# Three attention layers in one pipeline: another order of the blocks on TensorE, ScalarE and VectorE

## The chip, the cores and the metric

The kernel runs on one core of a Trainium2 chip. Its engines are called by their names in the profile: PE (TensorE), ACT (ScalarE), DVE (VectorE), POOL (GpSimd) and SP (SyncE, which issues the transfers). Each executes its own queue in order, and they meet at semaphores. The metric is the device time of one execution in microseconds; before the change the median of three runs is 3112.98 us (3111.56 to 3114.53).

## The reference

The input x has 32 samples of 256 nodes with 384 features, and adj is a 256 x 256 mask per sample. A graph attention layer of 12 heads comes first (layer norm behind it), and then three layers of this form, with 6 heads of 64:

```
q, k, v = heads(x @ Wq + bq), heads(x @ Wk + bk), heads(x @ Wv + bv)
scores  = q k^T / sqrt(64) + where(adj, 0, -9e15)
ctx     = softmax(scores) v          (heads put side by side)
x       = layernorm(x + ctx @ Wf + bf)
```

The change touches only the three layers. They make 96 passes, one for each sample and layer.

## The kernel before, in words

Products in fp32 accuracy are made as three matmuls on parts: each operand is split into a high part (ACT writes it, `..._hi`) and a low part (DVE writes the rest, `..._lo`). One sample is in flight in three stages at once. A function `slot(cur, nxt, prev)` exists for each engine. It says in which order the engine does its work on three samples: the next (`nxt`: transposes of x, projections), the current (`cur`: scores and softmax, the first products with v), and the one before (`prev`: the last contexts, the output product, layer norm). The order is written by hand, and an engine's queue follows it word for word. Seven pairs of slots are unrolled in a loop that runs twice per layer; one pair stands ahead of it and one behind.

The six heads go in three pairs, c = 0, 1, 2. The blocks of PE in a slot are:

- `transpose_x`: x of nxt, two blocks of three transposes, into the banks a_pj.
- `make_qk` c (qk0, qk1, qk2): 18 matmuls on the 256 columns, and `make_v` t (v0, v1): nine on 384 columns. They too write the two banks a_pj, by turns in the order x0, x1, qk0, v0, qk1, v1, qk2, back0, back1. The bank of a block must have been read before the next but one block writes it.
- `pair_of_scores` c: 12 matmuls into a_s0 and a_s1, one bank per head of the pair.
- `pair_of_transposes` c: 8 transposes of the probabilities into a_pt.
- `pair_of_contexts` c: 8 matmuls with v into a_cx.
- `make_back` t (back0, back1): nine matmuls with Wf, into a_pj.

ACT reads behind PE: `high_xt`, `high_qk`, `copy_v`, `high_ct`, and `even_pt`, which copies the even head's transposed probabilities. It also makes `exp` h for each head. DVE makes the low parts (`low_xt`, `low_qk`, `low_ct`), `odd_pt`, `mask_and_max` h (mask, maximum and the move of the scores from PSUM to logits), `normalise` h (the softmax division), `add_back` and `statistics`. POOL adds the bias, applies the layer norm and makes the mask; the change leaves its queue as it is.

These waits in the code are used below. `copy_v` waits for the contexts of the sample before last in the pipeline, since v has two buffers (for nxt, that is prev): `act.wait_ge(contexts, at(DC, half, u, -DC))`. `mask_and_max` h waits until exp h-2 has read its logits buffer: `held(dve, exped, at(HEADS, half, u, h - 1), passed)`. `make_back` 1 waits until low_qk 2 of nxt has read the bank: `pe.wait_ge(pj_read, split_of(*nxt, QK[2]))`. `pair_of_scores` c waits for the maxima of the pair before.

Of the kernel before, what the change touches and what calls it, by code (L numbers as in the profile page):

```python
# [765 lines left out]
def attention_phase(nc, y, adj, w, b_col, b_row, ident_dram, w_stage, w_loaded):  # L766
# [7 lines left out]
    with ExitStack() as ctx:  # L774
# [201 lines left out]
        def _(act):  # L976
# [34 lines left out]
            def slot(cur, nxt, prev, layers, opening=False, part=None):  # L1011
                cur_layer, nxt_layer, prev_layer = layers
                if prev:
                    even_pt(*prev, 1)
                    exp(*prev, 5)
                    high_ct(*prev, 0, prev_layer)
                if nxt:
                    high_xt(*nxt, 0)
                    high_xt(*nxt, 1)
                if prev:  # L1020
                    high_ct(*prev, 1, prev_layer)

                if nxt:
                    high_qk(*nxt, 0, nxt_layer)
                if cur:
                    exp(*cur, 0)
                if prev:
                    even_pt(*prev, 2)
                if cur:
                    exp(*cur, 1)  # L1030

                if nxt:
                    high_qk(*nxt, 1, nxt_layer)
                    copy_v(*nxt, 0)
                if cur:
                    exp(*cur, 2)
                if prev:
                    high_ct(*prev, 2, prev_layer)
                if cur:
                    exp(*cur, 3)  # L1040
                    exp(*cur, 4)

                if nxt:
                    copy_v(*nxt, 1)
                if cur:
                    even_pt(*cur, 0)
                if nxt:
                    high_qk(*nxt, 2, nxt_layer)

# [7 lines left out]
        def _(dve):  # L1057
# [58 lines left out]
            def slot(cur, nxt, prev, layers, opening=False, part=None):  # L1116
# [4 lines left out]
                if prev:  # L1121
                    odd_pt(*prev, 2)
                    low_ct(*prev, 0, prev_layer)
# [3 lines left out]
                if prev:  # L1127
                    low_ct(*prev, 1, prev_layer)

                if nxt:  # L1130
                    low_qk(*nxt, 0, nxt_layer)
                if cur:
                    normalise(*cur, 0)
                    mask_and_max(*cur, 2)
                    mask_and_max(*cur, 3)
                    normalise(*cur, 1)

                if nxt:
# [21 lines left out]
                if cur:  # L1160
                    normalise(*cur, 5)
# [9 lines left out]
        def _(pe):  # L1171
# [86 lines left out]
            def slot(cur, nxt, prev, layers, opening=False, part=None):  # L1258
                _, nxt_layer, prev_layer = layers
                if nxt:  # L1260
                    transpose_x(*nxt, 0, opening)
                    transpose_x(*nxt, 1, opening)
                if prev:
                    pair_of_contexts(*prev, 1)
                    pair_of_transposes(*prev, 2)

                if nxt:
                    make_qk(*nxt, 0, nxt_layer)
                    make_v(*nxt, 0, nxt_layer)
                if cur:  # L1270
# [85 lines left out]
```

## Time and profile before

| | |
|---|---|
| median of the runs | 3112.98 us |
| profiled execution | 3112.98 us, span 3110.9 us |
| PE busy | 2997.0 us, 96% |
| DVE busy | 2449.5 us, 79% |
| ACT busy | 2075.1 us, 67% |
| POOL busy | 1259.6 us, 40% |
| mean granted PE clock | 0.990 |

The graph attention layer fills about the first 887 us, the three attention layers the rest. In a timeline row the first number is the start from the span's beginning, the second the time from the first start to the last end of the merged instructions; `x8` means eight merged. The distance between the starts of two neighbouring blocks on PE is what a block costs, since matmuls overlap. In brackets stands the idle time of the engine ahead of the row and what ended it.

### The profile page before, as it was taken

Reading aid. Unit: us, or ns where it says so; the run is one execution under the profiler, and the core shown is the slowest. Engines: PE = TensorE matmul, PEld = TensorE weight load, DVE = VectorE, ACT = ScalarE, POOL = GpSimd, SP = SyncE. Lnnn points to the kernel's source line nnn. Section 1 sums busy time; section 2 is a strip of 40 time slices with the busy share of each in tenths; the row PEclk is TensorE's granted clock in tenths of the full one; section 3 lists DMA queues with packets and bytes.
Section 4 is the critical chain, followed back from the end, with each engine's and each line's share of the span. In section 5 each row is a group of like instructions: output and inputs, shape, how many; then the busy total and the mean of one; then the engine's idle time right before and its main releaser. Section 6 shows DMA issues by size and latency. Waiting matters only on the chain. (4 is left out here: it accounts for less than half of the span.)

```text
span 3110.9 us, 79352 instructions
## 1 busy us (share of the span) xinstructions
PE 2997.0 (96%) x23584; PEld 2574.3 (83%) x23584; DVE 2449.5 (79%) x8333; ACT 2075.1 (67%) x6348; POOL 1259.6 (40%) x1206
## 2 busy tenths in 40 slices
PE   7999999999959999999999999999999999999997
PEld 6888788788748888888888888888888888888886
DVE  5888888888848787777878778778787877778786
ACT  6999999999935556555555555555555565555554
POOL 2666666666634232232325323223232323323233
PEclk9999999999979999999999999999999999999999
DMA  2111111111021111111111111111111111111110
GB/s 79 35 35 34 36 35 35 36 34 35 23 73 34 35 40 40 35 45 34 45 35 65 45 34 45 35 35 45 35 45 34 40 40 36 44 35 40 39 40 26
DMA packets 107188, 123.96 MB, mean 40 GB/s; under 512 B 39680, under 2 KB 106240, under 8 KB 106240
## 3 DMA queue, kind: packets, MB, share of 16 engines
q1 hardware_dynamic: 106752, 118.67, 12.0%
q8 instruction: 210, 3.44, 0.4%
q14 instruction: 226, 1.85, 0.2%
HBM read 68.31 MB, written 50.33 MB: 38 GB/s over the span
## 5 line engine op out<-in xcount | busy, mean ns | idle before, releaser
L936 POOL TENSOR_TENSOR a_residual<-a_x,a_br 128x384 f32<-128x384 f32 x192 | 190.7, 1013 | 1424.7 <-DVE a_mix L1106 1409.9
L997 ACT ACTIVATE a_probs<-a_logits,a_nmax 128x256 f32<-128x256 f32 x1152 | 572.9, 502 | 32.8 <-DVE a_nmax L1078 32.8
L990 ACT ACTIVATE a_qk_hi<-a_pj,a_bc 128x256 fp32r<-128x256 f32 x576 | 241.9, 471 | 497.3 <-PE a_pj L98 497.3
L96 PE MATMUL a_pj<-a_xt_hi,a_w_lo 128*128 128x256 f32 x1728 | 505.4, 292 | 6.6 <-DVE a_xt_lo L1063 6.2
L97 PE MATMUL a_pj<-a_xt_lo,a_w_hi 128*128 128x256 f32 x1728 | 487.6, 282 | 0.0
L98 PE MATMUL a_pj<-a_xt_hi,a_w_hi 128*128 128x256 f32 x1728 | 487.4, 282 | 0.0
L1068 DVE SCALAR_TENSOR_TENSOR a_qk_lo<-a_pj,a_bc,a_qk_hi 128x256 fp32r<-128x256 f32 x576 | 252.3, 479 | 247.2 <-ACT a_qk_hi L990 240.9
L1078 DVE CUSTOM_DVE_ANT_0 a_logits<-a_s,a_mask 128x256 f32<-128x256 f32 x1152 | 432.1, 419 | 7.0 <-PE a_s L1230 2.3
L1099 DVE TENSOR_SCALAR a_probs<-a_probs,a_recs 128x256 f32<-128x256 f32 x1152 | 416.5, 403 | 20.5
L356 ACT ACTIVATE g_exps<-g_v,g_nmax 128x256 f32<-128x256 f32 x768 | 386.1, 520 | 2.5
L96 PEld LDWEIGHTS a_pj<-a_xt_hi,a_w_lo 128*128 128x128 f32 x1728 | 327.4, 189 | 20.5 <-issue 7.2
L97 PEld LDWEIGHTS a_pj<-a_xt_lo,a_w_hi 128*128 128x128 f32 x1728 | 328.5, 190 | 0.3 <-issue 0.3
L98 PEld LDWEIGHTS a_pj<-a_xt_hi,a_w_hi 128*128 128x128 f32 x1728 | 328.2, 190 | 0.0
L1242 PEld LDWEIGHTS a_pt<-a_ident,a_probs 128*128 128x128 f32 x2304 | 256.4, 142 | 84.3 <-DVE a_probs L1099 40.8
L949 POOL TENSOR_SCALAR a_out<-a_mix,a_mv,a_rstd 128x384 f32<-128x384 f32 x192 | 316.8, 1658 | 19.8 <-issue 11.1
L1009 ACT ACTIVATE a_ct_hi<-a_cx,a_bc 128x256 fp32r<-128x256 f32 x288 | 135.6, 471 | 278.7 <-PE a_cx L1254 278.7
L1242 PE MATMUL a_pt<-a_ident,a_probs 128*128 128x128 f32 x2304 | 313.3, 279 | 4.8 <-DVE a_probs L1099 3.8
L1254 PE MATMUL a_cx<-a_pt_copy,a_v 128*64 128x256 f32 x2304 | 314.1, 394 | 1.3 <-DVE a_ct_lo L1090 1.3
L529 DVE CUSTOM_DVE_ANT_0 g_v<-g_z,g_v 128x256 f32<-128x256 f32 x768 | 282.0, 417 | 40.3 <-ACT g_v L350 39.1
L1086 DVE COPY a_pt_copy<-a_pt 128x512 f32<-128x512 f32 x288 | 198.5, 689 | 64.4 <-PE a_pt L1242 60.6
L1004 ACT ACTIVATE a_pt_copy<-a_pt 128x512 f32<-128x512 f32 x288 | 169.5, 589 | 112.1 <-PE a_pt L1242 112.0
L350 ACT ACTIVATE g_v<-g_z 128x512 f32<-128x512 f32 x384 | 218.5, 606 | 6.4 <-PE g_z L666 6.3
(118 smaller groups left out, 7804.9 us busy)
## 6 DMA issues: line engine op xcount, KB each, us to landing
a_x<-y SPq DMA_DIRECT2D x96, 384.0 KB, 3.1
y<-a_out SPq DMA_DIRECT2D x96, 384.0 KB, 2.5
g_x<-x SPq DMA_DIRECT2D x32, 384.0 KB, 3.1
y<-g_out SPq DMA_DIRECT2D x32, 384.0 KB, 2.5
w_stage<-att_w SPq DMA_DIRECT2D x3, 2304.0 KB, 11.1
a_adj<-adj SPq DMA_DIRECT2D x96, 64.0 KB, 2.9
g_adj<-adj SPq DMA_DIRECT2D x32, 64.0 KB, 2.9
g_w_stage<-gat_w SPq DMA_DIRECT2D x1, 1152.0 KB, 5.7
```

Of the source, the lines that this page charges most:

```text
L96: pe.matmul(out, a[1], b[0], start=first, stop=False)
L97: pe.matmul(out, a[0], b[1], start=False, stop=False)
L98: return pe.matmul(out, a[0], b[0], start=False, stop=last)
L356: last = act.activation(exps[:, h % 4, t, :], v_sb[:, h % 3, t, :], ACT.Exp, scale=-1.0, bias=nmax[:, u, h, t:t + 1], accum_out=sums[:, u, ...
L529: last = dve.tensor_tensor_reduce(out=v_sb[:, h % 3, t, :], in0=z_ps[h % 2][:, t, :], in1=v_sb[:, h % 3, t, :], scale=-1.0, scalar=BIG, op ...
L949: pool.tensor_scalar(out_sb[u][:, t, :], mix[:, t, :], mv[:, t, 0:1], rstd[:, t:t + 1], ALU.subtract, ALU.mult).then_inc(ln_done, 1)
L997: last = act.activation(probs[:, (HEADS * u + h) % 4, t, :], logits[:, h % 2, t, :], ACT.Exp, scale=-1.0, bias=nmax[:, u, h, t:t + 1], acc ...
L1068: last = dve.scalar_tensor_tensor(qk_lo[u][:, c, m, :], bank(u, f"qk{c}")[:, m * N:(m + 1) * N], bc[:, layer, m, c:c + 1], f32(qk_hi[u][:, ...
L1078: last = dve.tensor_tensor_reduce(out=logits[:, h % 2, t, :], in0=s_ps[h % 2][:, t, :], in1=mask[u][:, t, :], scale=-HEAD_DIM ** -0.5, sca ...
L1099: last = dve.tensor_scalar(probs[:, (HEADS * u + h) % 4, t, :], probs[:, (HEADS * u + h) % 4, t, :], recs[:, u, h, t:t + 1], None, ALU.mult)
L1242: last = pe.transpose(pt_ps[h % 2][:, kt, t * P:(t + 1) * P], probs[:, i, t, kt * P:(kt + 1) * P], ident[:, :])
L1254: last = pe.matmul(cx_ps[(DC * u + c) % 2][rows_of(s), 0:N], v_sb[u][:, kt, h * HEAD_DIM:(h + 1) * HEAD_DIM], pt_sb[:, pt_slot(u, h), kt, ...
```

## The change

The order of the blocks within a slot is changed on PE, ACT and DVE. Scores pair 0 is made at the start of the slot in which its sample is current, not at the end of the slot before. Transposes pair 1 comes last in the slot, with its copies (`even_pt` 1, `odd_pt` 1), `exp` 5, `high_ct` 0 and `low_ct` 0 ahead of the slot's end. back0 and back1 stand side by side. v1 goes ahead of scores pair 2. `pair_of_scores` waits for the low parts only at c = 0, and then for all three pairs.

```diff
--- before.py
+++ after.py
@@ -1010,42 +1010,42 @@
 
             def slot(cur, nxt, prev, layers, opening=False, part=None):
                 cur_layer, nxt_layer, prev_layer = layers
-                if prev:
-                    even_pt(*prev, 1)
-                    exp(*prev, 5)
-                    high_ct(*prev, 0, prev_layer)
                 if nxt:
                     high_xt(*nxt, 0)
                     high_xt(*nxt, 1)
+                if cur:
+                    exp(*cur, 0)
+                if prev:
+                    even_pt(*prev, 2)
+                if nxt:
+                    high_qk(*nxt, 0, nxt_layer)
+                if cur:
+                    exp(*cur, 1)
                 if prev:
                     high_ct(*prev, 1, prev_layer)
-
-                if nxt:
-                    high_qk(*nxt, 0, nxt_layer)
-                if cur:
-                    exp(*cur, 0)
-                if prev:
-                    even_pt(*prev, 2)
-                if cur:
-                    exp(*cur, 1)
-
+                if nxt:
+                    copy_v(*nxt, 0)
+
+                if cur:
+                    exp(*cur, 2)
                 if nxt:
                     high_qk(*nxt, 1, nxt_layer)
-                    copy_v(*nxt, 0)
-                if cur:
-                    exp(*cur, 2)
+                if cur:
+                    exp(*cur, 3)
+                    even_pt(*cur, 0)
                 if prev:
                     high_ct(*prev, 2, prev_layer)
-                if cur:
-                    exp(*cur, 3)
+                if nxt:
+                    copy_v(*nxt, 1)
+
+                if cur:
                     exp(*cur, 4)
-
-                if nxt:
-                    copy_v(*nxt, 1)
-                if cur:
-                    even_pt(*cur, 0)
                 if nxt:
                     high_qk(*nxt, 2, nxt_layer)
+                if cur:
+                    exp(*cur, 5)
+                    high_ct(*cur, 0, cur_layer)
+                    even_pt(*cur, 1)
 
             act.wait_ge(w_loaded, 16)
             for m in range(4):
@@ -1118,47 +1118,48 @@
                 if nxt:
                     low_xt(*nxt, 0)
                     low_xt(*nxt, 1)
-                if prev:
-                    odd_pt(*prev, 2)
-                    low_ct(*prev, 0, prev_layer)
                 if cur:
                     mask_and_max(*cur, 0)
                     mask_and_max(*cur, 1)
                 if prev:
+                    odd_pt(*prev, 2)
+                if cur:
+                    normalise(*cur, 0)
+                if nxt:
+                    low_qk(*nxt, 0, nxt_layer)
+                if cur:
+                    normalise(*cur, 1)
+                if prev:
                     low_ct(*prev, 1, prev_layer)
 
-                if nxt:
-                    low_qk(*nxt, 0, nxt_layer)
-                if cur:
-                    normalise(*cur, 0)
+                if cur:
                     mask_and_max(*cur, 2)
                     mask_and_max(*cur, 3)
-                    normalise(*cur, 1)
-
+                    normalise(*cur, 2)
                 if nxt:
                     low_qk(*nxt, 1, nxt_layer)
-                if prev:
-                    low_ct(*prev, 2, prev_layer)
-                if cur:
-                    mask_and_max(*cur, 4)
-                    normalise(*cur, 2)
+                if cur:
                     odd_pt(*cur, 0)
                     normalise(*cur, 3)
-
+                if prev:
+                    low_ct(*prev, 2, prev_layer)
+
+                if cur:
+                    mask_and_max(*cur, 4)
+                    mask_and_max(*cur, 5)
+                    normalise(*cur, 4)
                 if nxt:
                     low_qk(*nxt, 2, nxt_layer)
-                if cur:
-                    mask_and_max(*cur, 5)
-                    odd_pt(*cur, 1)
                 if prev:
                     add_back(*prev, 0)
                 if cur:
-                    normalise(*cur, 4)
+                    normalise(*cur, 5)
                 if prev:
                     add_back(*prev, 1)
                     statistics(*prev)
                 if cur:
-                    normalise(*cur, 5)
+                    odd_pt(*cur, 1)
+                    low_ct(*cur, 0, cur_layer)
 
             dve.wait_ge(w_loaded, 16)
             for m in range(4):
@@ -1221,7 +1222,8 @@
             def pair_of_scores(half, u, c):
 
 
-                pe.wait_ge(pj_read, split_of(half, u, QK[c]))
+                if c == 0:
+                    pe.wait_ge(pj_read, split_of(half, u, QK[2]))
                 pe.wait_ge(maxed, at(HEADS, half, u, 2 * c))
                 q, k = [[part[u][:, c, m, :] for part in (qk_hi, qk_lo)] for m in (Q, K)]
                 for t in range(NT):
@@ -1260,37 +1262,36 @@
                 if nxt:
                     transpose_x(*nxt, 0, opening)
                     transpose_x(*nxt, 1, opening)
+                if cur:
+                    pair_of_scores(*cur, 0)
                 if prev:
                     pair_of_contexts(*prev, 1)
                     pair_of_transposes(*prev, 2)
-
                 if nxt:
                     make_qk(*nxt, 0, nxt_layer)
                     make_v(*nxt, 0, nxt_layer)
+
                 if cur:
                     pair_of_scores(*cur, 1)
                 if nxt:
                     make_qk(*nxt, 1, nxt_layer)
-
                 if prev:
                     pair_of_contexts(*prev, 2)
                 if cur:
                     pair_of_transposes(*cur, 0)
+                if nxt:
+                    make_v(*nxt, 1, nxt_layer)
+
+                if cur:
                     pair_of_scores(*cur, 2)
                 if nxt:
-                    make_v(*nxt, 1, nxt_layer)
                     make_qk(*nxt, 2, nxt_layer)
-
                 if prev:
                     make_back(*prev, 0, nxt, prev_layer)
-                if cur:
+                    make_back(*prev, 1, nxt, prev_layer)
+                if cur:
+                    pair_of_contexts(*cur, 0)
                     pair_of_transposes(*cur, 1)
-                if prev:
-                    make_back(*prev, 1, nxt, prev_layer)
-                if nxt:
-                    pair_of_scores(*nxt, 0)
-                if cur:
-                    pair_of_contexts(*cur, 0)
 
             start(pe, pj_made, back_made, scores, transposed, contexts)
             pe.wait_ge(ident_loaded, 16)
```

What this makes of the queues is shown at three places. ACT, ordinary slot, from `high_qk` 1 on. L990 is `high_qk`, L981 `copy_v`, L997 `exp`, L1009 `high_ct`; a_v0 is a v buffer of nxt. Before:

```order
L990 ACTIVATE a_qk_hi0<-a_pj0,a_bc 128x256 [waits a_pj_made]
L990 ACTIVATE a_qk_hi0<-a_pj0,a_bc 128x256
L979 REGISTER_ALU
L980 ISA [waits a_pj_made]
L981 ACTIVATE a_v0<-a_pj1 128x384 [waits a_contexts]
L994 REGISTER_ALU
L997 ACTIVATE a_probs,a_sums<-a_logits,a_nmax 128x256 [waits a_transposed,a_maxed]
L997 ACTIVATE a_probs,a_sums<-a_logits,a_nmax 128x256
L1007 REGISTER_ALU
L1009 ACTIVATE a_ct_hi0<-a_cx0,a_bc 128x256 [waits a_back_made,a_contexts]
```

After, from `high_ct` 1 on:

```order
L1007 REGISTER_ALU
L1008 ISA [waits a_contexts]
L1009 ACTIVATE a_ct_hi0<-a_cx1,a_bc 128x256 [waits a_back_made]
L979 REGISTER_ALU
L980 ISA [waits a_pj_made]
L981 ACTIVATE a_v0<-a_pj1 128x384 [waits a_contexts]
L994 REGISTER_ALU
L997 ACTIVATE a_probs,a_sums<-a_logits,a_nmax 128x256 [waits a_transposed,a_maxed]
L997 ACTIVATE a_probs,a_sums<-a_logits,a_nmax 128x256
L988 REGISTER_ALU
L990 ACTIVATE a_qk_hi0<-a_pj0,a_bc 128x256 [waits a_pj_made]
L990 ACTIVATE a_qk_hi0<-a_pj0,a_bc 128x256
```

`copy_v` 0, with its wait for a_contexts, has moved from behind `high_qk` 1 to ahead of `exp` 2, and `high_qk` 1 now follows that `exp`.

DVE, the same slot, around `low_qk` 2 (L1068). L1086 is `odd_pt`, L1096 and L1099 `normalise`, L1078 `mask_and_max`, L1106 `add_back`. Before:

```order
L1085 ISA [waits a_transposed]
L1086 COPY a_pt_copy<-a_pt1 128x512 [waits a_contexts]
L1096 RECIPROCAL a_recs<-a_sums 128x2 [waits a_exped]
L1099 TENSOR_SCALAR a_probs<-a_probs,a_recs 128x256 [waits a_inverted]
L1099 TENSOR_SCALAR a_probs<-a_probs,a_recs 128x256
L1066 REGISTER_ALU
L1068 SCALAR_TENSOR_TENSOR a_qk_lo1<-a_pj1,a_bc,a_qk_hi1 128x256 [waits a_pj_hi]
L1068 SCALAR_TENSOR_TENSOR a_qk_lo1<-a_pj1,a_bc,a_qk_hi1 128x256
L1075 REGISTER_ALU
```

After:

```order
L1078 ISA a_logits,a_nmax<-a_s1,a_mask0 128x256 [waits a_scores,a_exped]
L1078 ISA a_nmax 128x1
L1078 ISA a_logits,a_nmax<-a_s1,a_mask0 128x256
L1078 ISA a_nmax 128x1
L1096 RECIPROCAL a_recs<-a_sums 128x2 [waits a_exped]
L1099 TENSOR_SCALAR a_probs<-a_probs,a_recs 128x256 [waits a_inverted]
L1099 TENSOR_SCALAR a_probs<-a_probs,a_recs 128x256
L1066 REGISTER_ALU
L1068 SCALAR_TENSOR_TENSOR a_qk_lo1<-a_pj1,a_bc,a_qk_hi1 128x256 [waits a_pj_hi]
L1068 SCALAR_TENSOR_TENSOR a_qk_lo1<-a_pj1,a_bc,a_qk_hi1 128x256
L1105 REGISTER_ALU [waits a_ln_done,a_x_biased]
L1106 TENSOR_TENSOR a_mix<-a_pj0,a_residual1 128x384 [waits a_back_made]
```

`low_qk` 2 came behind `normalise` 3; now `mask_and_max` 4 and 5 and `normalise` 4 stand ahead of it. `normalise` 4 waits for `exp` 4 (a_exped), which waits for `mask_and_max` 4.

PE after the change, back0 and the first matmul of back1 (L96 to L98; PE's lines are one or two higher in the changed file, so L1210 and L1212 were L1209 and L1211):

```order
L1210 REGISTER_ALU [waits a_ct_split]
L96 MATMUL a_pj1<-a_w_hi0,a_ct_lo0 128x384 [waits a_v_read]
L97 MATMUL a_pj1<-a_w_lo0,a_ct_hi0 128x384
L98 MATMUL a_pj1<-a_w_hi0,a_ct_hi0 128x384
L96 MATMUL a_pj1<-a_w_hi0,a_ct_lo0 128x384
L97 MATMUL a_pj1<-a_w_lo0,a_ct_hi0 128x384
L98 MATMUL a_pj1<-a_w_hi0,a_ct_hi0 128x384
L96 MATMUL a_pj1<-a_w_hi0,a_ct_lo0 128x384
L97 MATMUL a_pj1<-a_w_lo0,a_ct_hi0 128x384
L98 MATMUL a_pj1<-a_w_hi0,a_ct_hi0 128x384
L1212 REGISTER_ALU
L96 MATMUL a_pj0<-a_w_hi0,a_ct_lo0 128x384 [waits a_pj_read]
```

Before, the eight transposes of pair 1 stood between the last L98 of back0 and the first L96 of back1. That L96 waits for a_pj_read in both kernels.

## Rows read from the trace of the kernel before

**Rows 1.** Windows: time, busy us of PE, PEld, DVE, ACT, POOL; clock, DMA share, GB/s.

```profile
1002.03:3051.34 2049.31, 2038.20 (x16203) 1766.96 (x16201) 1622.43 (x5580) 1175.25 (x3600) 645.35 (x639) 1.00 0.13 40
...
2347.32:2369.91 22.59, 22.59 (x183) 19.60 (x181) 18.01 (x63) 13.12 (x40) 7.00 (x8) 1.00 0.13 39
```

**Rows 2.** Timeline of PE, one ordinary slot: start, us, instruction.

```profile
2349.13 1.10 PE L1242 MATMUL a_pt<-a_ident,a_probs 128*128 128x128 f32 x8
...
2349.99 0.36 PE L96 MATMUL a_pj<-a_xt_hi,a_w_lo 128*128 128x256 f32 x1
...
2357.11 1.08 PE L1254 MATMUL a_cx<-a_pt_copy,a_v 128*64 128x256 f32 x8
...
2358.12 1.09 PE L1242 MATMUL a_pt<-a_ident,a_probs 128*128 128x128 f32 x8
...
2359.15 0.39 PE L1230 MATMUL a_s<-a_qk_hi,a_qk_lo 64*128 64x256 f32 x2
...
2360.06 0.45 PE L96 MATMUL a_pj<-a_w_hi,a_xt_lo 128*128 128x384 f32 x1
...
2361.76 0.28 PE L96 MATMUL a_pj<-a_xt_hi,a_w_lo 128*128 128x256 f32 x1
...
2363.89 0.33 PE L96 MATMUL a_pj<-a_w_hi,a_ct_lo 128*128 128x384 f32 x1
...
2365.45 1.03 PE L1242 MATMUL a_pt<-a_ident,a_probs 128*128 128x128 f32 x8
...
2366.24 0.42 PE L96 MATMUL a_pj<-a_w_hi,a_ct_lo 128*128 128x384 f32 x1
...
2367.99 0.39 PE L1230 MATMUL a_s<-a_qk_hi,a_qk_lo 64*128 64x256 f32 x2
```

**Rows 3.** Timeline of ACT, the same slot.

```profile
2358.30 0.50 ACT L981 ACTIVATE a_v<-a_pj 128x384 f32<-128x384 f32 x1 [0.24 <-PE a_cx L1254]
...
2358.69 0.50 ACT L997 ACTIVATE a_probs<-a_logits,a_nmax 128x256 f32<-128x256 f32 x1
...
2359.67 0.46 ACT L1009 ACTIVATE a_ct_hi<-a_cx,a_bc 128x256 fp32r<-128x256 f32 x1
...
2361.37 0.51 ACT L997 ACTIVATE a_probs<-a_logits,a_nmax 128x256 f32<-128x256 f32 x1 [0.26 <-DVE a_nmax L1078]
...
2364.09 0.84 ACT L990 ACTIVATE a_qk_hi<-a_pj,a_bc 128x256 fp32r<-128x256 f32 x2 [0.76 <-PE a_pj L98]
```

**Rows 4.** Timeline of DVE, the same slot.

```profile
2360.16 0.48 DVE L1090 SCALAR_TENSOR_TENSOR a_ct_lo<-a_cx,a_bc,a_ct_hi 128x256 fp32r<-128x256 f32 x1 [1.20 <-ACT a_ct_hi L1009]
...
2360.57 0.41 DVE L1078 CUSTOM_DVE_ANT_0 a_logits<-a_s,a_mask 128x256 f32<-128x256 f32 x1
...
2361.25 0.16 DVE L1096 RECIPROCAL a_recs<-a_sums 128x2 f32<-128x2 f32 x1
...
2361.98 0.68 DVE L1086 COPY a_pt_copy<-a_pt 128x512 f32<-128x512 f32 x1
...
2362.58 0.15 DVE L1096 RECIPROCAL a_recs<-a_sums 128x2 f32<-128x2 f32 x1
...
2364.97 0.87 DVE L1068 SCALAR_TENSOR_TENSOR a_qk_lo<-a_pj,a_bc,a_qk_hi 128x256 fp32r<-128x256 f32 x2 [1.58 <-ACT a_qk_hi L990]
...
2365.76 0.41 DVE L1078 CUSTOM_DVE_ANT_0 a_logits<-a_s,a_mask 128x256 f32<-128x256 f32 x1
```

**Rows 5.** Waits of the whole run: us in total, times, longest us.

```profile
ACT a_v L981 <- PE a_cx L1254: 17.9, 94, 0.2
```

**Rows 6.** Timeline of DVE and PE around 1683.

```profile
1683.28 0.55 DVE L1106 TENSOR_TENSOR a_mix<-a_pj,a_residual 128x384 f32<-128x384 f32 x1
...
1683.88 0.55 PE L1180 MATMUL a_pj<-a_ident,a_x 128*128 128x128 f32 x3 [0.86 <-DVE a_mix L1106]
```

**Rows 7.** Timeline of PE behind two loop boundaries.

```profile
1298.00 0.87 PE L1180 MATMUL a_pj<-a_ident,a_x 128*128 128x128 f32 x6 [2.19 <-issue]
...
2030.34 1.98 PE L1254 MATMUL a_cx<-a_pt_copy,a_v 128*64 128x256 f32 x8
```

More of the change, by code:

```diff
@@ L1019, in slot @@
                     high_xt(*nxt, 1)
-                if prev:
-                    high_ct(*prev, 1, prev_layer)
-                if nxt:
-                    high_qk(*nxt, 0, nxt_layer)
                 if cur:
@@ L1028, in slot @@
                     even_pt(*prev, 2)
+                if nxt:
+                    high_qk(*nxt, 0, nxt_layer)
                 if cur:
                     exp(*cur, 1)
+                if prev:
+                    high_ct(*prev, 1, prev_layer)
                 if nxt:
-                    high_qk(*nxt, 1, nxt_layer)
                     copy_v(*nxt, 0)
@@ L1036, in slot @@
                     exp(*cur, 2)
+                if nxt:
+                    high_qk(*nxt, 1, nxt_layer)
+                if cur:
+                    exp(*cur, 3)
+                    even_pt(*cur, 0)
                 if prev:
                     high_ct(*prev, 2, prev_layer)
-                if cur:
-                    exp(*cur, 3)
-                    exp(*cur, 4)
                 if nxt:
@@ L1045, in slot @@
                 if cur:
-                    even_pt(*cur, 0)
+                    exp(*cur, 4)
                 if nxt:
                     high_qk(*nxt, 2, nxt_layer)
+                if cur:
+                    exp(*cur, 5)
+                    high_ct(*cur, 0, cur_layer)
+                    even_pt(*cur, 1)
             act.wait_ge(w_loaded, 16)
@@ L1127, in slot @@
                 if prev:
-                    low_ct(*prev, 1, prev_layer)
+                    odd_pt(*prev, 2)
+                if cur:
+                    normalise(*cur, 0)
                 if nxt:
@@ L1132, in slot @@
                 if cur:
-                    normalise(*cur, 0)
+                    normalise(*cur, 1)
+                if prev:
+                    low_ct(*prev, 1, prev_layer)
+                if cur:
                     mask_and_max(*cur, 2)
                     mask_and_max(*cur, 3)
-                    normalise(*cur, 1)
+                    normalise(*cur, 2)
                 if nxt:
                     low_qk(*nxt, 1, nxt_layer)
+                if cur:
+                    odd_pt(*cur, 0)
+                    normalise(*cur, 3)
                 if prev:
@@ L1143, in slot @@
                     mask_and_max(*cur, 4)
-                    normalise(*cur, 2)
-                    odd_pt(*cur, 0)
-                    normalise(*cur, 3)
+                    mask_and_max(*cur, 5)
+                    normalise(*cur, 4)
                 if nxt:
                     low_qk(*nxt, 2, nxt_layer)
-                if cur:
-                    mask_and_max(*cur, 5)
-                    odd_pt(*cur, 1)
                 if prev:
@@ L1285, in slot @@
                     make_back(*prev, 0, nxt, prev_layer)
-                if cur:
-                    pair_of_transposes(*cur, 1)
-                if prev:
                     make_back(*prev, 1, nxt, prev_layer)
-                if nxt:
-                    pair_of_scores(*nxt, 0)
                 if cur:
                     pair_of_contexts(*cur, 0)
+                    pair_of_transposes(*cur, 1)
             start(pe, pj_made, back_made, scores, transposed, contexts)
```

## The prediction, made before the changed kernel ran

> **What bounds the kernel now.** Read the windows first. In the 2049.31 us from 1002.03 to 3051.34 PE is busy 2038.20 us, and the slot from 2347.32 to 2369.91 shows 22.59 us of PE in 22.59 us, at clock 1.00 [rows 1]. Such a slot is one pass of the attention pipeline (transposes of the next sample, its projections, the scores of the current one, the output product of the one before). 90 slots of 22.59 us would fill 2033.1 us of that stretch; the other 16.2 us lie at the loop's boundaries. So in an ordinary slot nothing waits on PE: the order of its blocks is free, and every wait of ACT or DVE is covered. The change can win only what block boundaries cost PE, and loses whatever a new wait puts in front of PE.
>
> The starts of the PE blocks in that slot [rows 2] give their lengths (each to the next block's start): contexts 2357.11 to 2358.12, 1.01 us; eight transposes of cur pair 0, 1.03; scores pair 2, 0.91; v1, 1.70; qk2, 2.13; back0, 1.56; transposes of cur pair 1, 0.79; back1, 1.75. The rows of ACT and DVE in the same slot [rows 3, 4] show who is behind whom.
>
> Three dependencies matter. They stand in the code and are the same in both kernels. (a) copy_v of the next sample waits until the contexts pair 2 of prev are made, since both use the same v buffer. The waits show that this one is real and so far nearly free: ACT waited 94 times, 17.9 us in all, never over 0.2 us [rows 5]. (b) logits has two buffers, so mask_and_max of head h waits for exp of head h-2. (c) back1 writes the PSUM bank that held qk2, so it waits for low_qk of pair 2.
>
> **The change part by part.** *PE's own time.* No matmul is added or removed. Boundaries change. Transposes of cur pair 0 now stand between contexts and products, as those of prev pair 2 do (2349.13 to 2349.99, 0.86): -0.17. v1 now stands between transposes and scores, as back1 did: 1.75, +0.05. qk2 now follows scores and pays that entry, which I take at 0.09 (v1 behind scores takes 0.14 more than back0, nine products too, behind products). back1 is no longer cut by transposes: 1.59 (back0's 1.56 and 0.03 for going into contexts) against 1.75, -0.16. Transposes of cur pair 1 now come behind contexts and before the next x transposes, which I put at +0.14 less 0.05 for the latter (bounds 0 and 0.24, since the three groups of eight take 0.79 to 1.03). Scores pair 0 only moves. Sum -0.17+0.05+0.09-0.16+0.09 = -0.10; bounds -0.2 and 0. The slot without waits is 22.49 us.
>
> *The wait that ends last.* On ACT, copy_v 0 stood behind high_qk 1; now it stands ahead of exp 2 and high_qk 1, right behind exp 1 and high_ct 1. ACT comes to it early and stands there: behind qk0's end it has only high_qk 0, exp 1 and high_ct 1 to do, while PE makes v0, scores 1 and all of qk1 before these contexts. Everything behind it in the queue (exp 2, high_qk 1, exp 3, even_pt 0, ...) starts from the contexts pair 2 of prev, and with it DVE, whose normalise 2 waits for exp 2 and stands ahead of low_qk 1. From there I add starts, with C = start of contexts pair 2 of prev (2357.11 in the old slot):
>
> copy_v starts at C+1.19 (2358.30). exp 2 at +0.39 (2358.69): C+1.58. high_qk 1 one exp later, +0.98 (2358.69 to 2359.67): C+2.56. low_qk 1 on DVE starts 0.88 after high_qk (2364.09 to 2364.97): C+3.44; normalise 2 fits in the meantime. Then DVE is back to back: low_qk 1 takes 0.79 (2364.97 to 2365.76), odd_pt 0 0.60 (2361.98 to 2362.58), normalise 3 0.73 (2361.25 to 2361.98, exp 3 is done by then), low_ct 2 0.41 (2360.16 to 2360.57). mask_and_max 4 thus starts at C+3.44+0.79+0.60+0.73+0.41 = C+5.97. exp 4 starts 0.80 behind it (2360.57 to 2361.37): C+6.77. It stands ahead of high_qk 2 on ACT, which starts 0.98 later: C+7.75. low_qk 2 starts 0.88 later and takes 0.87: done at C+9.50. PE goes 0.05 after such a release (a_mix ends at 1683.28+0.55 = 1683.83, PE's transpose starts at 1683.88 [rows 6]): C+9.55.
>
> PE itself reaches back1 at C + contexts 1.01 + transposes 0.86 + v1 1.75 + scores 0.91 + qk2 2.22 + back0 1.56 = C+8.31. It waits 1.24 us; in other slots copy_v starts at C+1.13, which makes it 1.18. I take 1.2. Queued behind back1 on PE are contexts 0 and transposes 1 of cur and then the whole next slot; ACT's high_ct 0 and even_pt 1 and DVE's add_back 1 and statistics wait for them, and all move as one, so nothing wins the stall back. Before, the same low_qk 2 ended at 2364.97+0.87 = 2365.84 and back1 started at 2366.24: 0.40 in hand, given by transposes 1 (0.79) between back0 and back1, and by an ACT that was idle when qk2 ended.
>
> *Covers that hold.* copy_v 0 is done at C+1.69, v1 now wants it at C+1.87: 0.2 in hand, where it had 1.3 or more. low_qk 1 is done at C+4.31, qk2 now wants it at C+4.53: 0.2 in hand. Contexts 1 of prev wants even_pt 1 and odd_pt 1, whose transposes now end the slot before; x transposes (0.75) and scores (0.91) lie between, against about 1.3 for the DVE copy, 0.3 or more in hand. low_xt gains room: scores and contexts now both lie ahead of qk0. The first half of the slot stays PE's.
>
> *Sum.* A slot costs -0.10+1.2 = +1.10 us; 94 slots have next, current and previous samples: +103 us. The first two slots and the last two have no such chain; scores moved by one slot there cancel, within 2 us. The boundary losses (16.2 us) I leave as they are, with +5 as upper bound, since ACT's last work now ends with the slot and its refill is less covered. The profiled execution took 3112.98 us with a span of 3110.9, so 2.1 lie around the span, and it is also the median of the runs. 3112.98 + 103 = 3216; I say 3215.
>
> **The rivals.** *Only back1's cover is lost (0.13).* If the copy_v wait delays nothing, high_qk 2 starts as soon as qk2 is done, as before: low_qk 2 ends 2365.84-2363.89 = 1.95 behind qk2's end, and back0 gives 1.56: 0.44 with the release. The slot is +0.34, the kernel +32: 3145. For it: in the rows before, ACT was free each time. Against: the DVE list above has no hole from C+3.44 on.
>
> *No wait at all, faster (0.07).* The place is again back1. If DVE and ACT find 1.2 us in the chain of 9.5 (say exp 4 starts so early that high_qk 2 goes at qk2's end, and low_qk 2 takes less than back0), only the -0.10 stays: -9 us, 3104. It decides from low_qk 2 done within 1.5 us of qk2's end, where every row shows 1.95; the full -0.2 would make it 3094.
>
> *More waits (0.13).* v1 and qk2 each have 0.2 in hand, and the loop's boundaries bare ACT's refill. A wait at v1 or qk2 does not add to back1's, which comes from the other engines, but an ACT or DVE instruction 0.05 slower, times six of them, does: +0.3 a slot, +28, and +5 at the boundaries: 3248.
>
> *PE's clock falls (0.02).* Behind a loop boundary at which PE had stood idle more than once, contexts took 1.98 us (2030.34) for the 1.08 of the ordinary slot, while behind a single idle of 2.19 us (1298.00) six transposes took their usual 0.87 [rows 2, 7]. If each 1.2 us wait brought the lower level, 1.2 GHz, for contexts and two groups of transposes, a slot would lose 2.5 us more: 3450. The Trainium skill, "TensorE: Matmul & The Clock Gate", section "A second HAM failure mode: psum-queue depth-cycling", tells of a kernel whose short idles between groups of matmuls made the clock swing between its two levels. By that rule 3450 would be the number; the 2.19 us row speaks against it, so it stays at 0.02.
>
> *The change doesn't act.* The order on each engine does change in every slot; it could only be without effect by the second rival.
>
> **How the numbers follow.** The forecast has 0.65, the others as given. The time is that of the forecast, 3215, with its own range 3200 to 3232 (copy_v's start by 0.06, PE's boundaries by 0.1 per slot). The range for 8 in 10 goes down to the lost-cover case, 3145, and up to part of the case of more waits, 3240. No change that a measurement can tell is within 0.2%, 6 us: 3107 to 3119. Faster: 0.06, the no-wait rival; same: 0.03, its edge and waits that eat just the -0.10; slower: 0.91.
>
> **What would show it.** Right: an ordinary slot of 23.6 to 23.8 us; one idle of PE in it, before back1, some 1.2 us, ended by DVE's a_qk_lo; ACT waiting 3 to 4 us at a_v for PE's a_cx in some 94 slots; DVE idle ahead of normalise 2; transposes of pair 0 at 0.86; clock 1.00. Wrong: a slot under 22.6, or 23.0 with high_qk 2 released by PE and not by exp 4; a wait at v1 or qk2; loop boundaries that cost much more or less than 16 us.

## The result: a wait of 1.14 us in every slot, 3.4% slower

The changed kernel takes 3219.81 us (median of four runs, 3218.68 to 3220.22) against 3113.76 of the kernel before on the same chips: a ratio of 1.0339, 95% interval 1.0321 to 1.0357. Its profiled execution has a span of 3217.9 us, 107.0 more than before.

The windows of the changed kernel, the steady stretch and one ordinary slot in it (columns as in [rows 1]):

```profile
1001.94:3157.88 2155.94, 2057.71 (x16203) 1752.87 (x16201) 1586.28 (x5581) 1160.93 (x3600) 631.26 (x639) 1.00 0.12 38
...
2346.99:2370.76 23.77, 22.79 (x182) 19.43 (x181) 17.60 (x62) 12.90 (x41) 6.84 (x8) 1.00 0.12 38
```

The slot has grown from 22.59 to 23.77 us, and PE is no longer busy throughout: 22.79 of 23.77. The clock is 1.00 as before. Over 90 slots that is 90 x 1.18 = 106.2 us, nearly all of the 107.0. What the stretch holds beyond 90 ordinary slots is 16 us, as before, so the loop's boundaries have no part in it, and what lies outside the stretch adds less than 1 us.

The waits of the whole changed kernel (us in total, times, longest us):

```profile
ACT a_v L981 <- PE a_cx L1256: 342.9, 94, 3.7
...
DVE a_recs L1096 <- ACT a_probs L997: 315.3, 193, 3.0
...
PE a_pj L96 <- DVE a_qk_lo L1068: 95.7, 96, 2.6
```

The first answers to [rows 5]: ACT still waits 94 times for the contexts ahead of `copy_v`, but 3.6 us each time where it was at most 0.2. The last is new: PE waits 96 times for `low_qk`, about 1 us each. Now one slot, first PE (columns as in [rows 2]):

```profile
2357.60 1.08 PE L1256 MATMUL a_cx<-a_pt_copy,a_v 128*64 128x256 f32 x8
...
2358.62 1.09 PE L1244 MATMUL a_pt<-a_ident,a_probs 128*128 128x128 f32 x8
...
2359.47 0.42 PE L96 MATMUL a_pj<-a_w_hi,a_xt_lo 128*128 128x384 f32 x1
...
2361.23 0.39 PE L1232 MATMUL a_s<-a_qk_hi,a_qk_lo 64*128 64x256 f32 x2
...
2362.13 0.38 PE L96 MATMUL a_pj<-a_xt_hi,a_w_lo 128*128 128x256 f32 x1
...
2364.35 0.34 PE L96 MATMUL a_pj<-a_w_hi,a_ct_lo 128*128 128x384 f32 x1
...
2367.05 0.44 PE L96 MATMUL a_pj<-a_w_hi,a_ct_lo 128*128 128x384 f32 x1 [0.98 <-DVE a_qk_lo L1068]
...
2368.81 1.08 PE L1256 MATMUL a_cx<-a_pt_copy,a_v 128*64 128x256 f32 x8
```

The contexts pair 2 of prev start at 2357.60, which is the C of the prediction. back0 starts at 2364.35 (C+6.75), and back1 would be due 1.56 later, as in [rows 2], at 2365.91 or C+8.31. It starts at 2367.05, C+9.45. The bracket shows 0.98 of idle, because it counts from the modelled end of back0's last matmul; from start to start the wait is 1.14. Next ACT, from `copy_v` on:

```profile
2358.74 0.49 ACT L981 ACTIVATE a_v<-a_pj 128x384 f32<-128x384 f32 x1 [3.64 <-PE a_cx L1256]
...
2359.12 0.50 ACT L997 ACTIVATE a_probs<-a_logits,a_nmax 128x256 f32<-128x256 f32 x1
...
2360.11 0.82 ACT L990 ACTIVATE a_qk_hi<-a_pj,a_bc 128x256 fp32r<-128x256 f32 x2
...
2364.27 0.51 ACT L997 ACTIVATE a_probs<-a_logits,a_nmax 128x256 f32<-128x256 f32 x1 [1.13 <-DVE a_nmax L1078]
...
2365.27 0.81 ACT L990 ACTIVATE a_qk_hi<-a_pj,a_bc 128x256 fp32r<-128x256 f32 x2
```

`copy_v` 0 (2358.74), `exp` 2, `high_qk` 1 (2360.11), then `exp` 4, which has waited 1.13 us for the maxima (2364.27), and right behind it `high_qk` 2 (2365.27), without any idle of its own, though qk2 was done when back0 began at 2364.35. And DVE:

```profile
2360.24 0.17 DVE L1096 RECIPROCAL a_recs<-a_sums 128x2 f32<-128x2 f32 x1 [2.89 <-ACT a_probs L997]
...
2360.97 0.87 DVE L1068 SCALAR_TENSOR_TENSOR a_qk_lo<-a_pj,a_bc,a_qk_hi 128x256 fp32r<-128x256 f32 x2
...
2361.76 0.68 DVE L1086 COPY a_pt_copy<-a_pt 128x512 f32<-128x512 f32 x1
...
2362.35 0.15 DVE L1096 RECIPROCAL a_recs<-a_sums 128x2 f32<-128x2 f32 x1
...
2363.07 0.48 DVE L1090 SCALAR_TENSOR_TENSOR a_ct_lo<-a_cx,a_bc,a_ct_hi 128x256 fp32r<-128x256 f32 x1
...
2363.47 0.41 DVE L1078 CUSTOM_DVE_ANT_0 a_logits<-a_s,a_mask 128x256 f32<-128x256 f32 x1
...
2365.39 0.17 DVE L1096 RECIPROCAL a_recs<-a_sums 128x2 f32<-128x2 f32 x1 [0.47 <-ACT a_probs L997]
...
2366.12 0.87 DVE L1068 SCALAR_TENSOR_TENSOR a_qk_lo<-a_pj,a_bc,a_qk_hi 128x256 fp32r<-128x256 f32 x2
...
2366.91 0.55 DVE L1106 TENSOR_TENSOR a_mix<-a_pj,a_residual 128x384 f32<-128x384 f32 x1
```

Before 2360.24 DVE stood idle for 2.89 us, waiting for `exp` 2. From there it works without a hole through `normalise` 2, `low_qk` 1, `odd_pt` 0, `normalise` 3, `low_ct` 2 and the mask blocks (from 2363.47); it waits 0.47 us for `exp` 4 (2365.39) and ends `low_qk` 2 at 2366.12+0.87 = 2366.99. PE goes at 2367.05. The reader is to see that DVE is busy only 17.6 of 23.8 us here. `low_qk` 2 is late because the list ahead of it starts late and has to be gone through first, not because a slot holds too much work for DVE.

Two paths lead from `exp` 4 to `low_qk` 2, and they arrive together. Over ACT, `high_qk` 2 ends at 2365.27+0.81 = 2366.08; over DVE, `normalise` 4 begins at 2365.39, and `low_qk` 2 follows it at 2366.12 without idle time. The prediction added up the first path only.

### The profile page after: what moved, and what is told of

It is laid out like the page before. It is cut to its first block and busy times, and to the rows that moved or that the text cites. A ratio compares the mean times of both kernels' runs of the same rounds, so it can differ in the third digit from the quotient of the medians.

```text
span 3217.9 us, 79478 instructions
## 1 busy us (share of the span) xinstructions
PE 3016.1 (94%) x23584; PEld 2560.1 (80%) x23584; DVE 2411.9 (75%) x8333; ACT 2059.6 (64%) x6348; POOL 1244.2 (39%) x1206
## 3 DMA queue, kind: packets, MB, share of 16 engines
q8 instruction: 210, 3.44, 0.4%
## 5 line engine op out<-in xcount | busy, mean ns | idle before, releaser
L997 ACT ACTIVATE a_probs<-a_logits,a_nmax 128x256 f32<-128x256 f32 x1152 | 573.9, 502 | 274.4 <-DVE a_nmax L1078 274.0
L96 PE MATMUL a_pj<-a_xt_hi,a_w_lo 128*128 128x256 f32 x1728 | 513.4, 297 | 4.5 <-DVE a_xt_lo L1063 3.7
L98 PE MATMUL a_pj<-a_xt_hi,a_w_hi 128*128 128x256 f32 x1728 | 484.2, 280 | 0.0
L1078 DVE CUSTOM_DVE_ANT_0 a_logits<-a_s,a_mask 128x256 f32<-128x256 f32 x1152 | 416.8, 417 | 4.2 <-PE a_s L1232 3.3
L1099 DVE TENSOR_SCALAR a_probs<-a_probs,a_recs 128x256 f32<-128x256 f32 x1152 | 393.6, 384 | 20.3
L96 PEld LDWEIGHTS a_pj<-a_xt_hi,a_w_lo 128*128 128x128 f32 x1728 | 325.9, 189 | 31.6 <-issue 4.3
L1068 DVE SCALAR_TENSOR_TENSOR a_qk_lo<-a_pj,a_bc,a_qk_hi 128x256 fp32r<-128x256 f32 x576 | 251.2, 478 | 132.1 <-ACT a_qk_hi L990 132.1
L1244 PEld LDWEIGHTS a_pt<-a_ident,a_probs 128*128 128x128 f32 x2304 | 248.7, 142 | 111.6 <-issue 110.8
L1096 DVE RECIPROCAL a_recs<-a_sums 128x2 f32<-128x2 f32 x576 | 92.2, 160 | 324.5 <-ACT a_probs L997 315.3
L98 PEld LDWEIGHTS a_pj<-a_xt_hi,a_w_hi 128*128 128x128 f32 x1728 | 326.3, 189 | 0.0
L990 ACT ACTIVATE a_qk_hi<-a_pj,a_bc 128x256 fp32r<-128x256 f32 x576 | 237.7, 463 | 136.2 <-PE a_pj L98 136.2
L1009 ACT ACTIVATE a_ct_hi<-a_cx,a_bc 128x256 fp32r<-128x256 f32 x288 | 135.4, 470 | 285.8 <-PE a_cx L1256 285.8
L981 ACT ACTIVATE a_v<-a_pj 128x384 f32<-128x384 f32 x192 | 95.0, 495 | 344.7 <-PE a_cx L1256 342.9
L96 PE MATMUL a_pj<-a_w_hi,a_ct_lo 128*128 128x384 f32 x576 | 205.1, 356 | 98.1 <-DVE a_qk_lo L1068 95.0
```

The costliest lines, as they stand in the source:

```text
L96: pe.matmul(out, a[1], b[0], start=first, stop=False)
L98: return pe.matmul(out, a[0], b[0], start=False, stop=last)
L997: last = act.activation(probs[:, (HEADS * u + h) % 4, t, :], logits[:, h % 2, t, :], ACT.Exp, scale=-1.0, bias=nmax[:, u, h, t:t + 1], acc ...
L1068: last = dve.scalar_tensor_tensor(qk_lo[u][:, c, m, :], bank(u, f"qk{c}")[:, m * N:(m + 1) * N], bc[:, layer, m, c:c + 1], f32(qk_hi[u][:, ...
L1078: last = dve.tensor_tensor_reduce(out=logits[:, h % 2, t, :], in0=s_ps[h % 2][:, t, :], in1=mask[u][:, t, :], scale=-HEAD_DIM ** -0.5, sca ...
L1099: last = dve.tensor_scalar(probs[:, (HEADS * u + h) % 4, t, :], probs[:, (HEADS * u + h) % 4, t, :], recs[:, u, h, t:t + 1], None, ALU.mult)
```

## The experiments

Each was timed against the kernel before on the same chip; the ratio is to that kernel, with its 95% interval in brackets. Slot lengths are those of the ordinary slots in the profile, from x transposes to x transposes. The changed kernel has 23.77 us, the one before 22.59.

### copy_v 0 back behind high_qk 1

```diff
-                if nxt:
-                    copy_v(*nxt, 0)
                 if cur:
                     exp(*cur, 2)
                 if nxt:
                     high_qk(*nxt, 1, nxt_layer)
+                    copy_v(*nxt, 0)
```

> The changed kernel with one move on ScalarE undone: copy_v 0 stands behind high_qk 1 again, not ahead of exp 2. Theory (the chain starts at copy_v's wait for the contexts): exp 2 and high_qk 1 no longer wait for contexts pair 2 of prev, exp 4 is done before qk2 ends, and only back1's lost cover is left: low_qk 2 ends 1.95 us behind qk2's end for back0's 1.56, a wait of about 0.44 us instead of 1.14. Slot 23.77 - 0.70 = 23.07, time 3219.8 - 94 x 0.70 = 3154. Rival (the place of copy_v is harmless, DVE's own length from normalise 2 to low_qk 2 makes the wait): 3220, slot 23.77. Rival (copy_v is all of it): slot 22.6, 3114.

Measured: 3163.33 us, ratio 1.0152 (1.0135 to 1.0169), slot 23.07. The waits of this kernel:

```profile
ACT a_v L981 <- PE a_cx L1255: 9.5, 49, 0.2
...
PE a_pj L96 <- DVE a_qk_lo L1067: 28.3, 94, 2.2
```

And PE, the starts of back0 and back1 in one slot:

```profile
2354.79 0.34 PE L96 MATMUL a_pj<-a_w_hi,a_ct_lo 128*128 128x384 f32 x1
...
2356.79 0.44 PE L96 MATMUL a_pj<-a_w_hi,a_ct_lo 128*128 128x384 f32 x1 [0.28 <-DVE a_qk_lo L1067]
```

The contexts hold ACT for 9.5 us in all at a_v instead of 342.9, and 0.3 us of idle is left in the brackets ahead of each back1. From start to start it is 2.00 us for the 1.56 of a back0 without a wait, so the wait is the expected 0.44. The slot is the expected one to the hundredth, so more than half of the loss came through copy_v and the rest through something else. The total is 9 us above the expectation: the opening (the first slots of the attention layers) took 5 us longer than in the changed kernel and the loop's boundaries 4 us. That part was not foreseen and was not studied.

### Transposes pair 1 back between back0 and back1

```diff
                 if prev:
                     make_back(*prev, 0, nxt, prev_layer)
+                if cur:
+                    pair_of_transposes(*cur, 1)
+                if prev:
                     make_back(*prev, 1, nxt, prev_layer)
                 if cur:
                     pair_of_contexts(*cur, 0)
-                    pair_of_transposes(*cur, 1)
```

> The changed kernel with transposes pair 1 put back between back0 and back1 on TensorE; the orders of ScalarE and VectorE as changed. Theory: low_qk 2 still ends 9.4 us behind the start of contexts pair 2, but back1 is due 0.79 later, so the wait shrinks from 1.14 to 0.35. The transposes themselves take 0.79 for 0.93, the x transposes 0.80 for 0.75. Slot 23.77 - 0.79 - 0.09 = 22.89, time 3220 - 94 x 0.88 = 3137. Rival (the cover alone is the cause, copy_v costs nothing): slot 22.5, 3105. Rival (what costs is the late transposes pair 1 as such, its copies late for contexts pair 1): the wait before contexts pair 1 would vanish with it; the profile after has none there.

Measured: 3136.96 us, ratio 1.0070 (1.0053 to 1.0087), slot 22.92.

```profile
ACT a_v L981 <- PE a_cx L1256: 343.5, 94, 3.7
...
PEld a_pj L96 <- DVE a_qk_lo L1068: 39.6, 98, 1.9
...
PE a_pj L96 <- DVE a_qk_lo L1068: 6.7, 14, 1.7
```

PE, transposes pair 1 and the first matmul of back1 in one slot:

```profile
2355.16 1.03 PE L1244 MATMUL a_pt<-a_ident,a_probs 128*128 128x128 f32 x8
...
2356.31 0.45 PE L96 MATMUL a_pj<-a_w_hi,a_ct_lo 128*128 128x384 f32 x1
```

ACT waits at a_v as long as in the changed kernel (343.5 us), and yet most of the loss is gone. The table of waits shows little of what is left (6.7 us before matmuls, 39.6 before weight loads), because the modelled ends of the transposes fill the time. From start to start the transposes take 1.15 us here and 0.79 in [rows 2], a wait of 0.36 in the slot, as expected. The same late chain now meets a back1 that is due 0.79 us later. Neither edit alone explains the wait of 1.14; the chain sets when `low_qk` 2 ends, and the block order sets when that is missed.

### Both back

The two diffs above together; everything else of the change stays.

> Both undone: copy_v 0 behind high_qk 1 and transposes pair 1 between back0 and back1; all else of the change stays (scores pair 0 at the slot's start, v1 ahead of scores pair 2, exp 5 and its followers within the slot). Theory: 0.79 of cover against 0.44 needed, no wait left on TensorE; slot about 22.55 (22.46 of blocks, back1 0.17 dearer behind transposes, 0.14 less for the transposes, 0.05 more for the x transposes), time 3219.8 - 94 x 1.22 = 3105 to 3109, just ahead of the kernel before (22.59). Rival (a third cause is left in the rest of the change): above 3119.

Measured: 3101.13 us, ratio 0.9955 (0.9939 to 0.9972), slot 22.547.

```profile
ACT a_v L981 <- PE a_cx L1255: 15.8, 88, 0.2
...
PE a_pj L96 <- DVE a_qk_lo L1067: 1.8, 1, 1.8
```

No steady wait is left ahead of back1, and the slot is the sum of PE's blocks. The kernel is faster than the one before, and by more than expected. A second timing of the same kernel in five rounds:

> The same kernel as the run with both undone (copy_v 0 behind high_qk 1, transposes pair 1 between back0 and back1), timed in five rounds: does its gain hold. Expected 3101, ratio 0.995 to 0.997, slot 22.547, boundaries near 8 us. If the boundaries differ by more than 5 us in this profile, their part is chance between executions and the steady part is the slot's 4 us alone.

Measured: 3099.23 us, ratio 0.9947 (0.9934 to 0.9961). The gain holds, some 14 to 16 us. The slot gives 90 x 0.047 = 4 us, and the boundaries of the loop lose 8.2 and 9.2 us in the two profiles where the kernel before loses 15.9; some 3 us more lie in the opening. PE at the start of the loop's second pass in the second layer, in the second of these profiles:

```profile
2019.07 0.87 PE L1180 MATMUL a_pj<-a_ident,a_x 128*128 128x128 f32 x6 [0.90 <-issue]
...
2022.38 1.08 PE L1255 MATMUL a_cx<-a_pt_copy,a_v 128*64 128x256 f32 x6 [0.96 <-issue]
```

It stood idle for 0.90 and 0.96 us here, and the granted clock stayed at 1.00. The kernel before at the same boundary:

```profile
2026.41 0.56 PE L1180 MATMUL a_pj<-a_ident,a_x 128*128 128x128 f32 x3 [1.78 <-issue]
...
2029.52 0.90 PE L1180 MATMUL a_pj<-a_ident,a_x 128*128 128x128 f32 x3 [2.54 <-issue]
```

It stood idle for 1.78 and 2.54 us, and from 2028 to 2032 its granted clock was 0.50; its contexts took 1.98 us [rows 7]. The mean granted clock of the whole execution is 0.993 here and 0.990 there.

### Where that gain comes from: scores pair 0 alone

The kernel before, with this edit on TensorE:

```diff
                     transpose_x(*nxt, 1, opening)
+                if cur:
+                    pair_of_scores(*cur, 0)
                 if prev:
                     pair_of_contexts(*prev, 1)
...
-                if nxt:
-                    pair_of_scores(*nxt, 0)
                 if cur:
                     pair_of_contexts(*cur, 0)
```

> The kernel before with one part of the change alone: on TensorE scores pair 0 goes to the start of the slot in which its sample is current; the other engines keep their orders. It asks where the kernel with copy_v and transposes put back (3101 us) gets its 13 us: 4 of them lie in the slot (22.547 for 22.594), some 3 in the opening, some 8 at the loop's boundaries (8 us lost there instead of 16). Theory A (moving scores pair 0 lets TensorE stand shorter at a boundary, where transposes of x are no longer followed by contexts at once): boundaries lose 8 to 10, slot 22.5 to 22.6, time 3102 to 3106. Theory B (it is the rest of the change, the queues of ScalarE and VectorE that end with the slot): boundaries lose 16, time 3110 to 3115. The shift of the scores costs nothing in the slot by either.

Measured: 3109.83 us (3105.57 to 3117.00 in 11 runs), ratio 0.9981 (0.9971 to 0.9990), slot 22.59. The boundaries of the profiled execution lose 17.4 us. The move of the scores alone brings 0.2%, not the 0.5% of the kernel with both undone, and its profile speaks for theory B, while its median lies at B's edge. The profiled execution took 3114.18 us, 4 us more than the median, so what the boundaries lose in a typical execution of this kernel is not shown. Which other part of the change shortens the stops at the boundaries stays open.

### Contexts pair 0 between back0 and back1

On top of copy_v 0 put back:

```diff
                 if prev:
                     make_back(*prev, 0, nxt, prev_layer)
+                if cur:
+                    pair_of_contexts(*cur, 0)
+                if prev:
                     make_back(*prev, 1, nxt, prev_layer)
                 if cur:
-                    pair_of_contexts(*cur, 0)
                     pair_of_transposes(*cur, 1)
```

> copy_v 0 behind high_qk 1, and contexts pair 0 of cur between back0 and back1 on TensorE, transposes pair 1 last in the slot. Theory: contexts give 1.01 us of cover against 0.44 needed, so no wait, and transposes pair 1 stay next to the x transposes. Slot 22.4 to 22.6, time 3095 to 3114. Rival (the wait before back1 is not for low_qk 2's lateness but for a fixed distance of the two bank turns): a wait stays and the slot is over 22.8, over 3130.

Measured: 3132.17 us, ratio 1.0052 (1.0035 to 1.0068), slot 22.77 to 22.83. PE, the starts of back0, contexts pair 0 and back1:

```profile
2356.16 0.34 PE L96 MATMUL a_pj<-a_w_hi,a_ct_lo 128*128 128x384 f32 x1
...
2357.81 1.08 PE L1255 MATMUL a_cx<-a_pt_copy,a_v 128*64 128x256 f32 x8
...
2358.83 0.45 PE L96 MATMUL a_pj<-a_w_hi,a_ct_lo 128*128 128x384 f32 x1
```

back1 starts 1.02 us behind the contexts, which is what contexts take, so the wait at back1 is gone, as the theory wants. The time is not: it is that of the rival, but its cause is a new wait that stands elsewhere. PE in the next slot, scores pair 0 and contexts pair 1 of prev:

```profile
2362.12 0.39 PE L1231 MATMUL a_s<-a_qk_hi,a_qk_lo 64*128 64x256 f32 x2
...
2363.25 1.08 PE L1255 MATMUL a_cx<-a_pt_copy,a_v 128*64 128x256 f32 x8 [0.15 <-issue]
```

Scores take 0.91 when nothing waits; here contexts start 1.13 behind them. DVE at that moment:

```profile
2361.18 1.01 DVE L1110 BATCH_NORM_STATS2 a_stats<-a_mix 128x6 f32<-128x384 f32 x2
...
2362.46 0.69 DVE L1085 COPY a_pt_copy<-a_pt 128x512 f32<-128x512 f32 x1
```

`odd_pt` 1 starts only at 2362.46, behind `statistics`, and lasts 0.69: to 2363.15, and contexts pair 1 need it. back1 now ends later against transposes pair 1, and `statistics` with it. The expectation had looked at back1's cover and not at that of the next wait in line. The repair, `odd_pt` 1 ahead of `statistics`:

```diff
                     add_back(*prev, 1)
-                    statistics(*prev)
                 if cur:
                     odd_pt(*cur, 1)
+                if prev:
+                    statistics(*prev)
+                if cur:
                     low_ct(*cur, 0, cur_layer)
```

> The run with contexts pair 0 between back0 and back1 (3132 us) with one more move on VectorE: odd_pt 1 goes ahead of statistics. In that run contexts pair 1 waited 0.22 us for odd_pt 1, which stood behind statistics. Theory: that wait goes, slot 22.80 to 22.60, time 3132 - 94 x 0.2 = 3113; low_xt 1 ends about 0.4 us later and may cost 0.1 at qk0, then 3122. Rival (the 0.22 us are a matter of TensorE's block order): 3132.

Measured: 3120.56 us, ratio 1.0018 (1.0009 to 1.0028), most slots 22.64 to 22.73. The wait of contexts pair 1 is gone (0.91 from scores to contexts again). Part of it came back ahead of qk0, where a delay was feared: transposes pair 2 take 0.93 to qk0's start in the median of the slots, for 0.85 in the run before. It gains 12 of 19 us.

### exp 4 behind high_qk 2

In the changed kernel, with copy_v where the change put it. First the edit on ScalarE, then the one on VectorE:

```diff
-                if cur:
-                    exp(*cur, 4)
                 if nxt:
                     high_qk(*nxt, 2, nxt_layer)
                 if cur:
+                    exp(*cur, 4)
                     exp(*cur, 5)
...
                     mask_and_max(*cur, 5)
-                    normalise(*cur, 4)
                 if nxt:
                     low_qk(*nxt, 2, nxt_layer)
+                if cur:
+                    normalise(*cur, 4)
```

> The changed kernel with one link of the chain cut and copy_v left where the change put it: on ScalarE exp 4 goes behind high_qk 2, on VectorE normalise 4 behind low_qk 2. Theory (low_qk 2 is late because exp 4 stands ahead of high_qk 2 and itself waits for mask_and_max 4, at the end of VectorE's list): high_qk 2 now goes 0.2 us behind qk2's end, VectorE is through with mask_and_max 5 by 7.24 us behind the start of contexts pair 2, low_qk 2 ends at 8.70 there and TensorE waits 0.44 instead of 1.14. Slot 23.07, time 3154, or 3163 if the loop's boundaries lose as in the run with copy_v back. Rival (VectorE's total work behind the contexts is the limit, whatever its order): the wait stays over 1 us, 3220.

Measured: 3160.28 us, ratio 1.0151 (1.0134 to 1.0168), slot 23.07.

```profile
ACT a_v L981 <- PE a_cx L1256: 342.9, 94, 3.7
...
PE a_pj L96 <- DVE a_qk_lo L1067: 28.5, 98, 1.2
```

And ACT, `high_qk` 2 in one slot:

```profile
2372.05 0.84 ACT L990 ACTIVATE a_qk_hi<-a_pj,a_bc 128x256 fp32r<-128x256 f32 x2 [1.42 <-PE a_pj L98]
```

ACT waits as long at a_v as in the changed kernel, 342.9 us, and the loss falls to the same slot as with copy_v put back. `high_qk` 2 now waits for PE's qk2, no longer for `exp` 4: the chain is cut at its other end. A slot holds the same work for DVE as before the edit, so DVE's total was not the limit. The edit takes `exp` 4 out of ACT's path and `normalise` 4 out of DVE's at once, so it does not tell which of the two paths held `low_qk` 2. The time lies between the two expected ones; the boundaries lose 16 us, as in the changed kernel, and the opening takes 4 us longer than there.

### copy_v early, in the kernel before

On ScalarE:

```diff
                 if nxt:
-                    high_qk(*nxt, 1, nxt_layer)
                     copy_v(*nxt, 0)
+                    high_qk(*nxt, 1, nxt_layer)
```

> The kernel before with one part of the change alone: on ScalarE copy_v 0 goes ahead of high_qk 1 (behind exp 1). Theory (a late start of the chain costs only where the cover is short): high_qk 1 starts at 1.58 us behind the start of contexts pair 2 instead of 0.11, and exp 2 at 2.3 instead of 1.58; the list behind it ends with copy_v 1 and even_pt 0 by 6.9 us, and qk2's end is at 6.78, so high_qk 2 is not late, and transposes pair 1 still cover low_qk 2: slot 22.59, time 3114, within 5 us. Rival (copy_v ahead of high_qk 1 costs in itself): slot over 22.9, 3145 or more.

Measured: 3111.40 us, ratio 0.9989 (0.9979 to 0.9998), slot 22.593.

```profile
ACT a_v L981 <- PE a_cx L1254: 240.2, 94, 2.8
...
PE a_pj L96 <- DVE a_qk_lo L1068: 0.5, 2, 0.3
```

ACT now waits 240.2 us at a_v instead of 17.9, and the kernel is not slower. A wait of 2.6 us per slot on ACT costs nothing as long as what is behind it reaches PE in time.

## Why the prediction held, and the step that missed

*The bound* was read right: PE-bound slots, in which a new wait ahead of PE adds its whole length. The kernel took 3219.81 us for the forecast 3215.

*The chain* held link by link. Behind C, predicted and measured: copy_v 1.19 and 1.14, exp 2 1.58 and 1.52, high_qk 1 2.56 and 2.51, low_qk 1 3.44 and 3.37, mask_and_max 4 5.97 and 5.87, exp 4 6.77 and 6.67, high_qk 2 7.75 and 7.67, low_qk 2's end 9.50 and 9.39, back1 9.55 and 9.45. The durations of [rows 3, 4] could be carried over since the instructions are the same ones in another order. back0 started at C+6.75 as summed, which makes back1 due at C+8.31, so the wait was 1.14 for the 1.2 of the sum. One thing was read wrongly: the prediction says that DVE's list has no hole from C+3.44 on, but DVE waited 0.47 us for `exp` 4 ahead of `normalise` 4, and from there its own path was as late as ACT's. The runs with copy_v back and with exp 4 moved cut the chain at either end and both give a slot of 23.07, the 0.44 us of the lost-cover rival.

*The missed step* is PE's own time: the slot without waits was put at 22.49 (-0.10), and it is 23.77-1.14 = 22.63 (+0.04). The difference is more than made up by back1. The sum gave it 1.59, back0's 1.56 and 0.03 for going into contexts, and it took 2368.81-2367.05 = 1.76. Two terms are in this. The step into contexts costs 0.09 and not 0.03: in the run with contexts pair 0 between the two, back0 goes into contexts without a wait and takes 2357.81-2356.16 = 1.65. The other 0.11 is what the wait adds beyond its own length. back1's first matmul lasts 0.44 behind the wait, like the 0.42 behind transposes at 2366.24 in [rows 2], against 0.34 for back0's. Of the gain of 0.16 from joining back0 and back1, 0.10 would be left without a wait; behind the wait there was none. The other blocks came as put: transposes pair 0 0.85 (0.86), v1 1.76 (1.75), qk2 2.22 (2.22), x transposes 0.75, transposes pair 1 0.93; qk0 took 2.20 where it had taken 2.22. The errors, +0.14 in the blocks and -0.06 in the wait, make +0.08 a slot: 1.18 for 1.10.

That the time came within 5 us is in part luck. 94 slots of +1.18 would be 110.9 us, and the span grew by 107.0. The first two slots of the attention layers took 38.3 us where the kernel before took 42.3. The prediction had let the first and last slots cancel within 2 us; this made up for about half of the 7.5 us that the 94 slots would cost beyond the forecast.

*Covers.* copy_v 0 ends at 2358.74+0.49 = C+1.63 and v1 starts at C+1.87; low_qk 1 ends at C+4.24 and qk2 starts at C+4.53. Both held, and PE shows no wait there.

*The rivals.* Only back1's cover lost: true for 0.44 of the 1.14 us, and it is what is left when the chain is cut. More waits: none came. The clock stayed at 1.00 in the ordinary slots, in spite of an idle of about 1 us in each. The swing between two levels that the prediction took from the Trainium skill, "TensorE: Matmul & The Clock Gate", section "A second HAM failure mode: psum-queue depth-cycling", did not come in these slots. The boundaries lost 16 us, as assumed.

## What to carry to other kernels

When a hand-written order is changed, go through each queue for waits that moved ahead of other work, and follow what is behind them until it meets the bound engine; a wait that costs 0.2 us where it stands may stand 3.6 us elsewhere. Then compare that arrival with the cover in front of the consumer. In the changed kernel the early wait with the cover put back cost PE a wait of 0.36 us a slot, the shorter cover alone 0.44, and the two together 1.14. In the kernel before, where other work stands behind it, the early wait cost nothing. Joining two blocks of one kind saves a boundary on PE, but not if the second then waits, and after each repair the next wait in line has to be checked too.

## What the runs showed of the hardware

A block of nine products with Wf that ends in contexts took 1.65 us behind other products (back0 with contexts pair 0 behind it), 1.74 behind transposes (back1 with both edits undone), and 1.76 behind a wait, whether of 1.14 us or of 0.44 (back1 in the changed kernel and with copy_v put back). So a wait cost 0.11 us beyond its own length. Without a wait the same block took 1.56 when transposes followed it. Stops at the loop's boundaries differ between orders of the same instructions: 16 us in the kernel before and in the changed one, 17.4 with the scores moved, 8.2 and 9.2 with both edits undone, 20 with copy_v put back alone.
